# A fused attention and feed-forward kernel: the feed-forward part's copies, last down products and norms in another order, and a scale folded into the weights

## The chip, the cores and the metric

One Trainium2 chip, all 8 cores. Each core computes one of the 8 sequences (256 tokens of width 256) from beginning to end, with no exchange between cores. The metric is the device time in microseconds of the slowest core; lower is better.

## The reference

After a gated delta-rule attention layer with 32 heads (`_L0_attn_ref`, which holds a gated feed-forward block of its own), a second feed-forward block with ternary weights follows. Each of the two is followed by a layer norm over its input plus its output:

```
# end of the attention layer
x = x + o @ wo
h2 = _rmsnorm(x, norm2_w)
ffn = silu(h2 @ w1) * (h2 @ w3) @ w2          # 256 -> 1024 -> 256
return x + ffn
# second block
g = einsum('th,ih->ti', xf, gate_w) * gate_s  # 256 -> 704
u = einsum('th,ih->ti', xf, up_w) * up_s
out = einsum('ti,hi->th', silu(g) * u, down_w) * down_s
# around them
x = _layernorm(x + attn(x)); x = _layernorm(x + ffn(x))
```

Everything is float32. `down_s` has one factor for each of the 256 output columns.

## The kernel before

A core's program has two parts, one behind the other. `attention` takes the first 497 us and is not touched. `feed_forward` is the rest. By then every weight is in SBUF (`ffn_w`, with `down_s` spread over all 128 partitions), `y_sb` holds what the attention layer's feed-forward block starts from (the reference's x + o @ wo), and `x_sb` the layer's input. The part works on two token tiles (n = 0, 1; 128 tokens each) and in two stages: s = 0 is the attention layer's own feed-forward block (8 units of 128 inner columns), s = 1 the ternary one (6 units, the last of 64 columns). The order on each engine is the order in the code; engines meet at semaphores.

*Entry.* ACT squares `y_sb` (L1557), DVE turns the sums into means (L1596) and adds `y_sb` to `x_sb` (L1597), GpSimd takes the power -1/2 (`rs`, L1576), DVE writes `h2` for both tiles (L1600; the profile calls it h). TensorE transposes them (L1522), 128x128 at a time, into the two banks TU. Between such steps it multiplies an identity matrix into a free bank (`keep_warm`, L91: 8 times at the head of a stage, 2 times between the tiles, 3 times behind them); nothing reads these products. I call them fillers. ACT copies the two transposed banks into `hT` (L1562 in stage 0, times norm2_w, a scalar for each partition; L1564 in stage 1).

*Units.* For each unit TensorE multiplies gate and up (L1546: 4 products, each of which shows as two records of 128x256), ACT takes a tanh (L1571), DVE makes `t1` (L1605) and `gT` (L1609), and TensorE multiplies `gT` by the down matrix into one bank for each tile (L1534). The downs of unit f stand in the queue behind the up products of unit f + 2. Behind the last up products of a stage there are three units' downs left, 12 records: unit by unit, and in a unit tile 0, tile 1.

*Norms.* DVE, for tile 0 and then for tile 1: the residual (L1614; in stage 1 it is two steps, times `down_s` at L1616 and plus `x2` at L1618), statistics (L1620), aggregate (L1622), shift by epsilon (L1624), with a drain between each two. GpSimd takes the power (L1580) and DVE writes `x2` or, in stage 1, `fin` (L1627). TensorE transposes `x2` for stage 1, and ACT copies it to `hT`. SP sends each tile of `fin` out (L1511).

Of the kernel before, what the change touches and what calls it, by code (L numbers as in the profile page):

```python
# [39 lines left out]
IK = -(-INTER // P)  # L40
# [1423 lines left out]
def feed_forward(nc, ins, out, ctx, bank, x_sb, y_sb, ident, n2w, powers, ffn_w):  # L1464
# [4 lines left out]
    def sem(name):  # L1469
        return ctx.enter_context(nc.semaphore(name))  # L1470
# [22 lines left out]
    down_mm = sem("down_mm")  # L1493
    var_done, rstd_done, ln_done = sem("var_done"), sem("rstd_done"), sem("ln_done")
    out_done = sem("out_done")

# [6 lines left out]
    def width(s, f):  # L1503
        return LASTI if s == 1 and f == IK - 1 else P

    with nc.Block() as block:  # L1506
        @block.sync
        def _(sp):
            for n in range(TILES):
                sp.wait_ge(ln_done, TILES + n + 1)  # L1510
                sp.dma_start(out[n * P:(n + 1) * P, :], fin[:, n, :]).then_inc(out_done, 16)  # L1511
            sp.wait_ge(out_done, 16 * TILES)

        @block.tensor
        def _(pe):
            for s in range(2):
                src = (h2, x2)[s]
                keep_warm(pe, 8, TG[0], ident)
                for n in range(TILES):
                    pe.wait_ge((h2_done, ln_done)[s], n + 1)  # L1520
                    for k in range(KD):
                        mm = pe.transpose(TU[k][:, n * P:(n + 1) * P], src[:, n, k * P:(k + 1) * P], ident[:, :])  # L1522
                        if n == TILES - 1:
                            mm.then_inc(turned, 1)
                    if n == 0:
                        keep_warm(pe, 2, TG[0], ident)
                keep_warm(pe, 3, TG[0], ident)

                def down(f):

                    pe.wait_ge(gated, before[s] + f + 1)
                    m = width(s, f)
                    for n in range(TILES):
                        mm = pe.matmul(TO[n][:, 0:D], gT[0:m, s, f, n * P:(n + 1) * P], ffn_w[downs[s]][0:m, f, :],  # L1534
                                       start=(f == 0), stop=(f == units[s] - 1))
                        if f == units[s] - 1:
                            mm.then_inc(down_mm, 1)

                pe.wait_ge(hT_done, KD * (s + 1))
                for f in range(units[s]):  # L1540
                    m, u = width(s, f), before[s] + f
                    need(pe, gated, u - 3)
                    for i in range(2):
                        w = ffn_w[ups[s][i]]
                        for k in range(KD):
                            mm = pe.matmul(TG[u % 4][0:m, i * S:(i + 1) * S], w[:, k, f * P:f * P + m], hT[:, s, k, :],  # L1546
                                           start=(k == 0), stop=(k == KD - 1))
                    mm.then_inc(up_mm, 1)
                    if f > 1:
                        down(f - 2)  # L1550
                down(units[s] - 2)
                down(units[s] - 1)

        @block.scalar
        def _(act):
            for n in range(TILES):
                act.activation(sq[:, n, :], y_sb[:, n, :], ACT.Square, accum_out=ssq[:, n:n + 1]).then_inc(ssq_done, 1)  # L1557
            for s in range(2):
                for k in range(KD):
                    act.wait_ge(turned, KD * s + k + 1)  # L1560
                    if s == 0:
                        op = act.activation(hT[:, s, k, :], TU[k][:, 0:S], ACT.Copy, scale=n2w[:, k:k + 1])  # L1562
                    else:
                        op = act.activation(hT[:, s, k, :], TU[k][:, 0:S], ACT.Copy)  # L1564
                    op.then_inc(hT_done, 1)
                for f in range(units[s]):
                    m, u = width(s, f), before[s] + f
                    act.wait_ge(up_mm, u + 1)
                    need(act, gated, u - 1)
                    scale = 0.5 if s == 0 else half_s[0:m, 0, f:f + 1]  # L1570
                    act.activation(th[0:m, u % 2, :], TG[u % 4][0:m, 0:S], ACT.Tanh, scale=scale).then_inc(tanh_done, 1)  # L1571

        @block.gpsimd
        def _(pool):
            pool.wait_ge(ms_done, 1)
            pool.tensor_tensor(rs[:, :], ms[:, :], powers[:, 1, 0:TILES], ALU.pow).then_inc(rs_done, 1)  # L1576
            for s in range(2):
                for n in range(TILES):
                    pool.wait_ge(var_done, TILES * s + n + 1)
                    pool.tensor_tensor(rstd[:, s, n:n + 1], var[:, s, n:n + 1], powers[:, 1, 0:1], ALU.pow).then_inc(rstd_done, 1)  # L1580

        @block.vector
        def _(dve):
            def scales():

                for i, name in enumerate(("gate_s", "up_s")):
                    for m, c in ((P, slice(0, IK - 1)), (LASTI, slice(IK - 1, IK))):
                        if i == 0:
                            dve.tensor_scalar(half_s[0:m, 0, c], ffn_w["gate_s"][0:m, c], 0.5, None, ALU.mult)
                        else:  # L1590
                            dve.tensor_tensor(half_s[0:m, 1, c], half_s[0:m, 0, c], ffn_w["up_s"][0:m, c], ALU.mult)
                    dve.drain()

            scales()
            dve.wait_ge(ssq_done, TILES)
            dve.tensor_scalar(ms[:, :], ssq[:, :], 1.0 / D, EPS, ALU.mult, ALU.add).then_inc(ms_done, 1)  # L1596
            dve.tensor_tensor(x_sb[:, :, :], x_sb[:, :, :], y_sb[:, :, :], ALU.add)  # L1597
            dve.wait_ge(rs_done, 1)
            for n in range(TILES):
                dve.tensor_scalar(h2[:, n, :], y_sb[:, n, :], rs[:, n:n + 1], None, ALU.mult).then_inc(h2_done, 1)  # L1600
            for s in range(2):
                for f in range(units[s]):
                    m, u = width(s, f), before[s] + f
                    dve.wait_ge(tanh_done, u + 1)
                    dve.scalar_tensor_tensor(out=t1[0:m, u % 2, :], in0=th[0:m, u % 2, :], scalar=1.0,  # L1605
                                             in1=TG[u % 4][0:m, 0:S], op0=ALU.add, op1=ALU.mult)
                    dve.drain()
                    scale = 0.5 if s == 0 else half_s[0:m, 1, f:f + 1]
                    dve.scalar_tensor_tensor(out=gT[0:m, s, f, :], in0=t1[0:m, u % 2, :], scalar=scale,  # L1609
                                             in1=TG[u % 4][0:m, S:2 * S], op0=ALU.mult, op1=ALU.mult).then_inc(gated, 1)  # L1610
                for n in range(TILES):
                    dve.wait_ge(down_mm, TILES * s + n + 1)
                    if s == 0:
                        dve.tensor_tensor(res[:, s, n, :], TO[n][:, 0:D], x_sb[:, n, :], ALU.add)  # L1614
                    else:
                        dve.tensor_tensor(res[:, s, n, :], TO[n][:, 0:D], ffn_w["down_s"][:, :], ALU.mult)  # L1616
                        dve.drain()
                        dve.tensor_tensor(res[:, s, n, :], res[:, s, n, :], x2[:, n, :], ALU.add)  # L1618
                    dve.drain()
                    dve.bn_stats(stats[:, s, n, :], res[:, s, n, :])  # L1620
                    dve.drain()
                    dve.bn_aggr(mv[:, s, n, :], stats[:, s, n, :])  # L1622
                    dve.drain()
# [56 lines left out]
```

## Time and profile before

| | |
|---|---|
| time before, median of 2 runs | 552.73 us (551.32 to 554.13) |
| the profiled execution | 551.87 us |
| its span on the slowest core (core 0) | 550.1 us |
| spans of the 8 cores | 542.3 to 550.1 us |
| mean granted TensorE clock of core 0 | 0.955 |
| PE / DVE / ACT / POOL busy over the span | 86% / 73% / 51% / 42% |
| the feed-forward part on core 0 | from 496.85 us on |
| share of the span in the chain that ended last: L1546, L1534 | 5%, 2% |

The page shows one execution, on its slowest core. Its chain runs back from the last instruction, each step to what released it. It goes through TensorE in the units of the feed-forward part, and through DVE, ACT and GpSimd at the entry, between the stages and at the end. The shares of busy time say little here, as nine tenths of the span are the attention part.

### The profile page before, as it was taken

Reading aid. Unit: us, or ns where it says so; the run is one execution under the profiler, and the core shown is the slowest. Engines: PE = TensorE matmul, PEld = TensorE weight load, DVE = VectorE, ACT = ScalarE, POOL = GpSimd, SP = SyncE. Lnnn points to the kernel's source line nnn. Section 1 sums busy time; section 2 is a strip of 40 time slices with the busy share of each in tenths; the row PEclk is TensorE's granted clock in tenths of the full one; section 3 lists DMA queues with packets and bytes.
Section 4 is the critical chain, followed back from the end, with each engine's and each line's share of the span. In section 5 each row is a group of like instructions: output and inputs, shape, how many; then the busy total and the mean of one; then the engine's idle time right before and its main releaser. Section 6 shows DMA issues by size and latency. Waiting matters only on the chain. (4 is left out here: it accounts for less than half of the span.)

```text
span 550.1 us, 26149 instructions; the slowest of 8 cores (542.3 to 550.1 us)
## 1 busy us (share of the span) xinstructions
PE 475.8 (86%) x11158; PEld 386.3 (70%) x11158; DVE 402.9 (73%) x1042; ACT 279.2 (51%) x719; POOL 228.4 (42%) x320
## 2 busy tenths in 40 slices
PE   6956989989888988999888889989889889798995
PEld 5745777777767776777776767777667668687883
DVE  1887769888886789878887798887787866323344
ACT  3723536774735468655563686736363744522110
POOL 3044353454553453545554526554445555210000
PEclk9998889899998899989999998998989999999998
DMA  7994011121212121212131212121100000000000
GB/s 180 280 295 122 12 32 53 31 72 31 71 32 79 33 61 31 71 32 71 32 80 32 62 32 58 34 62 32 60 13 24 4 24 2 4 1 1 0 2 19
DMA packets 23395, 29.79 MB, mean 54 GB/s; under 512 B 4656, under 2 KB 15856, under 8 KB 23280
## 3 DMA queue, kind: packets, MB, share of 16 engines
q1 hardware_dynamic: 23280, 28.11, 18.0%
q8 instruction: 89, 1.46, 1.2%
q14 instruction: 26, 0.21, 0.2%
HBM read 27.84 MB, written 0.26 MB: 51 GB/s over the span
## 5 line engine op out<-in xcount | busy, mean ns | idle before, releaser
L1093 DVE SCALAR_TENSOR_TENSOR conv<-bank,conv_all,conv 128x253 f32<-128x253 f32 (+2 forms) x288 | 124.6, 474 | 8.2 <-ACT conv L824 0.6
L1377 POOL TENSOR_TENSOR ksuf_q<-ksuf_q,totals 128x256 f32<-128x256 f32 x96 | 63.1, 657 | 124.9 <-PE bank L444 97.4
L395 PE MATMUL bank<-hT,w_qkv 128*128 128x256 f32 x384 | 101.3, 410 | 0.6 <-ACT gate_th L915 0.4
L395 PEld LDWEIGHTS bank<-hT,w_qkv 128*128 128x128 f32 x384 | 73.5, 201 | 12.2 <-issue 0.8
L1142 DVE TENSOR_TENSOR kq<-kq,totals 128x512 f32<-128x512 f32 x96 | 71.6, 746 | 4.7 <-PE bank L448 3.6
L860 ACT ACTIVATE X_low<-bank 128x64 f32<-128x64 f32 x64 | 14.4, 224 | 91.4 <-PE bank L517 89.6
L824 ACT ACTIVATE conv<-bank,conv_all 128x256 f32<-128x256 f32 x96 | 40.0, 470 | 32.2 <-PE bank L395 31.7
L444 PE MATMUL bank<-kq,ksuf_q 128*32 128x32 f32 x2560 | 38.4, 200 | 6.6 <-POOL ksuf_q L1377 2.8
L517 PE MATMUL bank<-X_low,IP_low 32*32 32x16 f32 x2048 | 31.3, 182 | 13.8 <-issue 10.0
L444 PEld LDWEIGHTS bank<-kq,ksuf_q 128*32 128x32 f32 x2560 | 29.1, 112 | 16.2 <-issue 8.5
L1161 DVE COPY_PREDICATED low<-masks_low,bank 128x128 f32<-128x128 int32 x80 | 27.6, 345 | 14.9 <-PE bank L444 14.4
L517 PEld LDWEIGHTS bank<-X_low,IP_low 32*32 32x32 f32 x2048 | 24.6, 109 | 19.6 <-issue 13.9
L475 PE MATMUL bank<-X_low,low 32*32 32x16 f32 x2048 | 29.9, 182 | 7.8 <-DVE low L1161 5.6
L91 PE MATMUL bank<-ident 128*128 128x128 f32 x178 | 27.8, 299 | 10.0 <-DMA ident<-in_identity 4.9
L617 PE MATMUL bank<-w_on,z_T 128*128 128x256 f32 x128 | 36.3, 408 | 0.0
L475 PEld LDWEIGHTS bank<-X_low,low 32*32 32x32 f32 x2048 | 23.2, 108 | 17.7 <-issue 8.8
L1377 POOL TENSOR_TENSOR ksuf_q<-ksuf_q,decay 128x256 f32<-128x256 f32 x16 | 17.2, 1076 | 43.5 <-DVE kq L1142 41.4
L1380 POOL TENSOR_TENSOR totals<-totals 128x128 f32<-128x128 f32 (+4 forms) x80 | 33.9, 424 | 0.0
L1210 DVE SCALAR_TENSOR_TENSOR y_sb<-bank,f_norm,y_sb 128x256 f32<-128x256 f32 x64 | 27.9, 478 | 7.9 <-PE bank L617 7.7
L91 PEld LDWEIGHTS bank<-ident 128*128 128x128 f32 x178 | 24.4, 206 | 11.9 <-DMA ident<-in_identity 4.9
L1417 POOL TENSOR_TENSOR X_low<-eye_blocks,gamma 128x128 f32<-128x128 f32 x16 | 11.8, 734 | 46.2 <-DVE gamma L1119 46.2
L1399 POOL TENSOR_TENSOR f_norm<-f_arg,powers 128x4 f32<-128x4 f32 x16 | 19.2, 1203 | 27.0 <-DVE f_arg L1233 27.0
(160 smaller groups left out, 1016.0 us busy)
## 6 DMA issues: line engine op xcount, KB each, us to landing
w_qkv<-in_w_qkv SPq DMA_DIRECT2D x48, 256.0 KB, 3.8
w_o<-in_wo SPq DMA_DIRECT2D x16, 256.0 KB, 2.8
w<-in_w SPq DMA_DIRECT2D x3, 1024.0 KB, 13.2
g_b<-in_g_b SPq DMA_DIRECT2D x16, 128.0 KB, 2.3
f_b<-in_f_b SPq DMA_DIRECT2D x13, 128.0 KB, 4.7
gate_T<-in_gate SPq DMA_DIRECT2D x1, 704.0 KB, 14.7
up_T<-in_up SPq DMA_DIRECT2D x1, 704.0 KB, 10.1
down_T<-in_down SPq DMA_DIRECT2D x1, 640.0 KB, 10.0
```

The source lines that it names most:

```text
L91: pe.matmul(into[:, 0:P], ident[:, :], ident[:, :], start=True, stop=True)
L395: mm = pe.matmul(projected(i, s)[:, e * S:(e + 1) * S], w_qkv[:, s % 2, i, k, e * HD:(e + 1) * HD], hT[:, k, :], start=(k == 0), stop=(k = ...
L444: mm = pe.matmul(ab_view(l)[c:c + BLK, :, n, :], block_cols(ksuf[:, s % 2, :], n, c // BLK), halves_of_two(kq[:, j, :, n * P + c:n * P + c ...
L475: mm = pe.matmul(PB[rows, n * HB:(n + 1) * HB], low[rows, l, n * BLK:(n + 1) * BLK], halves(X_low[rows, s % 2, 0, n * BLK:(n + 1) * BLK], ...
L517: mm = pe.matmul(XTB[rows, n * HB:(n + 1) * HB], IP_low[rows, l - 1, n * BLK:(n + 1) * BLK], halves(X_low[rows, s % 2, 1, n * BLK:(n + 1) ...
L617: mm = pe.matmul(MB[1][:, n * D:(n + 1) * D], z_T[:, chunk(2 * i + n)], w_on[:, i, :], start=True, stop=True)
L824: op = act.activation(conv[:, i, e * S:(e + 1) * S], projected(i, s)[:, e * S:(e + 1) * S], ACT.Copy, scale=conv_all[:, i, head, TAPS - 1: ...
L1093: op = dve.scalar_tensor_tensor(out=acc, in0=projected(i, s)[:, e * S:(e + 1) * S - back], scalar=conv_all[:, i, head, TAPS - 1 - back:TAP ...
L1142: dve.tensor_tensor(view, view, tot.unsqueeze(1).unsqueeze(3).to_broadcast([P, 2, r, m]), ALU.mult).then_inc(kq_up, 1)
L1210: op = dve.scalar_tensor_tensor(out=y, in0=MB[1][:, n * D:(n + 1) * D], scalar=f_norm[:, 2 * i + n:2 * i + n + 1], in1=y, op0=ALU.mult, op ...
L1377: pool.tensor_tensor(view, view, right.unsqueeze(2).to_broadcast([P, right.shape[1], m]), ALU.mult).then_inc(ks_up, 1)
L1380: pool.tensor_tensor(total(s, l + 1), tot[:, :, 0], tot[:, :, 1], ALU.mult).then_inc(total_up, 1)
```

## The change

Five edits, all in `feed_forward`:

- `down_s` is no longer multiplied into the result by DVE (L1616). GpSimd multiplies it into the down matrix in place, in two instructions (128 rows x 5 units x 256, and 64 rows x 256 of the last unit), queued right behind the power that makes `rs`; TensorE waits for them ahead of stage 1's first down.
- Of the two copies of `hT`, ACT makes the first and DVE the second, in both stages. DVE waits for both transposed banks.
- The three fillers behind the transposes become two.
- The downs of a stage's last two units go tile by tile: tile 0 of both units, then tile 1 of both. Each tile's end releases its norm.
- DVE interleaves the two tiles' norms and drains less often.

```diff
-                keep_warm(pe, 3, TG[0], ident)
+                keep_warm(pe, 2, TG[0], ident)
...
                 def down(f):
                     pe.wait_ge(gated, before[s] + f + 1)
+                    if s == 1 and f == 0:
+                        pe.wait_ge(down_scaled, 2)
                     for n in range(TILES):
+                        down_tile(f, n)
...
-                down(units[s] - 2)
-                down(units[s] - 1)
+                last = (units[s] - 2, units[s] - 1)
+                for n in range(TILES):
+                    for f in last:
+                        if n == 0:
+                            pe.wait_ge(gated, before[s] + f + 1)
+                        mm = down_tile(f, n)
+                    mm.then_inc(down_mm, 1)
...
         (scalar)
-                for k in range(KD):
-                    act.wait_ge(turned, KD * s + k + 1)
...
+                act.wait_ge(turned, KD * s + 1)
+                if s == 0:
+                    op = act.activation(hT[:, s, 0, :], TU[0][:, 0:S], ACT.Copy, scale=n2w[:, 0:1])
+                else:
+                    op = act.activation(hT[:, s, 0, :], TU[0][:, 0:S], ACT.Copy)
+                op.then_inc(hT_done, 1)
...
         (gpsimd)
             pool.tensor_tensor(rs[:, :], ms[:, :], powers[:, 1, 0:TILES], ALU.pow).then_inc(rs_done, 1)
+            for m, k0, k1 in ((P, 0, IK - 1), (LASTI, IK - 1, IK)):
+                w = ffn_w["down"][0:m, k0:k1, :]
+                pool.tensor_tensor(w, w, ffn_w["down_s"][0:m, :].unsqueeze(1).to_broadcast([m, k1 - k0, D]), ALU.mult
+                                   ).then_inc(down_scaled, 1)
...
         (vector)
             for s in range(2):
+                dve.wait_ge(turned, KD * (s + 1))
+                if s == 0:
+                    op = dve.tensor_scalar(hT[:, s, 1, :], TU[1][:, 0:S], n2w[:, 1:2], None, ALU.mult)
+                else:
+                    op = dve.tensor_copy(hT[:, s, 1, :], TU[1][:, 0:S])
+                op.then_inc(hT_done, 1)
...
-                    if s == 0:
-                        dve.tensor_tensor(res[:, s, n, :], TO[n][:, 0:D], x_sb[:, n, :], ALU.add)
-                    else:
-                        dve.tensor_tensor(res[:, s, n, :], TO[n][:, 0:D], ffn_w["down_s"][:, :], ALU.mult)
-                        dve.drain()
-                        dve.tensor_tensor(res[:, s, n, :], res[:, s, n, :], x2[:, n, :], ALU.add)
...
+                result(0)
+                dve.drain()
+                dve.bn_stats(stats[:, s, 0, :], res[:, s, 0, :])
+                result(1)
+                dve.drain()
+                dve.bn_aggr(mv[:, s, 0, :], stats[:, s, 0, :])
+                dve.bn_stats(stats[:, s, 1, :], res[:, s, 1, :])
+                dve.drain()
+                shifted(0)
+                dve.bn_aggr(mv[:, s, 1, :], stats[:, s, 1, :])
+                dve.drain()
+                shifted(1)
```

`result(n)` waits for tile n's downs and adds `x_sb` or `x2` to them; `shifted(n)` is the shift of L1624.

## Rows read from the trace of the kernel before

**Rows 1.** Windows: busy us (instructions) by engine, clock, DMA share, GB/s.
```profile
501.40:543.00 41.60, 40.60 (x197) 34.53 (x198) 15.16 (x38) 6.58 (x17) 1.20 (x2) 1.00 0.00 1
```

**Rows 2.** Timeline, entry: start us, us, engine, line, operation [idle before].
```profile
498.04 1.07 POOL L1576 TENSOR_TENSOR f_rs<-f_ms,powers 128x2 f32<-128x2 f32 x1 [5.07 <-DVE f_ms L1596]
499.14 0.62 DVE L1600 TENSOR_SCALAR h<-y_sb,f_rs 128x256 f32<-128x256 f32 x2 [0.59 <-POOL f_rs L1576]
...
499.55 0.44 PE L1522 MATMUL bank<-ident,h 128*128 128x128 f32 x2 [0.65 <-DVE h L1600]
...
500.58 0.84 ACT L1562 ACTIVATE f_hT<-bank,n2w 128x256 f32<-128x256 f32 x2 [2.82 <-PE bank L1522]
```

**Rows 3.** Timeline of the attention part, near 134.7 and 326.5, DVE and POOL.
```profile
134.66 0.65 POOL L1377 TENSOR_TENSOR ksuf_q<-ksuf_q,totals 128x256 f32<-128x256 f32 x1 [1.72 <-PE bank L444]
134.70 1.16 DVE L1142 TENSOR_TENSOR kq<-kq,totals 128x512 f32<-128x512 f32 x1
...
326.26 0.74 POOL L1377 TENSOR_TENSOR ksuf_q<-ksuf_q,totals 128x256 f32<-128x256 f32 x1 [4.84 <-PE bank L444]
...
326.52 1.03 DVE L1077 TENSOR_SCALAR expx<-expx 128x1024 f32<-128x1024 f32 x1
326.96 0.85 POOL L1380 TENSOR_TENSOR totals<-totals 128x128 f32<-128x128 f32 x1
```

**Rows 4.** Groups by form (busy us, mean ns); two lines: ns min/median/max.
```profile
L1386 POOL TENSOR_TENSOR kq<-ksuf_q,decay 128x512 f32<-128x512 f32 x16 | 20.3, 1272 | 19.4 <-ACT ksuf_q L839 19.4
...
L1380 POOL TENSOR_TENSOR totals<-totals 128x8 f32<-128x8 f32 x16 | 3.1, 197 | 0.0
...
L1142 DVE TENSOR_TENSOR kq<-kq,totals x96: 414/692/1168, 38.6 to 477.0; 128x512 f32<-128x512 f32 x80, 128x256 f32<-128x256 f32 x16
...
L1077 DVE TENSOR_SCALAR expx<-expx x8: 650/684/1026, 19.6 to 326.5; 128x1024 f32<-128x1024 f32 x8
```

**Rows 5.** Timeline of the seam between the two stages.
```profile
519.71 2.75 PE L1534 MATMUL bank<-w,gT 128*128 128x256 f32 x12
...
520.82 0.42 DVE L1609 SCALAR_TENSOR_TENSOR gT<-f_t,bank 128x256 f32<-128x256 f32 x1
522.07 0.42 DVE L1614 TENSOR_TENSOR res<-bank,x_sb 128x256 f32<-128x256 f32 x1 [0.83 <-PE bank L1534]
...
523.56 0.55 POOL L1580 TENSOR_TENSOR rstd<-var,powers 128x1 f32<-128x1 f32 x1 [24.45 <-DVE var L1624]
...
525.56 0.41 DVE L1627 TENSOR_SCALAR x<-res,mv,rstd 128x256 f32<-128x256 f32 x1 [0.45 <-POOL rstd L1580]
...
526.40 0.66 ACT L1564 ACTIVATE f_hT<-bank 128x256 f32<-128x256 f32 x2 [6.11 <-PE bank L1522]
```

**Rows 6.** Windows in the attention part, three stretches in succession.
```profile
401.70:405.00 3.30, 1.85 (x73) 1.34 (x68) 3.15 (x9) 3.20 (x9) 1.37 (x2) 1.00 0.00 0
405.10:408.40 3.30, 3.30 (x37) 2.13 (x32) 3.23 (x8) 1.55 (x5) 1.64 (x2) 0.50 0.02 5
408.50:411.90 3.40, 3.28 (x57) 2.59 (x57) 2.49 (x7) 2.20 (x8) 1.13 (x2) 1.00 0.13 39
```

**Rows 7.** Groups by form, feed-forward part: busy us, mean ns.
```profile
L1620 DVE BATCH_NORM_STATS2 stats<-res 128x6 f32<-128x256 f32 x4 | 1.7, 427 | 0.3
...
L1622 DVE BATCH_NORM_AGGREGATE mv<-stats 128x2 f32<-128x6 f32 x4 | 0.7, 182 | 0.3
...
L1624 DVE TENSOR_SCALAR var<-mv 128x1 f32<-128x1 f32 x4 | 0.6, 154 | 0.3
```

**Rows 8.** Timeline of the tail.
```profile
541.51 0.47 DVE L1609 SCALAR_TENSOR_TENSOR gT<-f_t,half_s,bank 64x256 f32<-64x256 f32 x1
542.33 0.73 PEld L1534 LDWEIGHTS bank<-down_T,gT 64*128 64x128 f32 x4 [0.33 <-DVE gT L1609]
543.06 0.42 DVE L1616 TENSOR_TENSOR res<-bank,down_s 128x256 f32<-128x256 f32 x1 [1.08 <-PE bank L1534]
...
547.54 0.41 DVE L1627 TENSOR_SCALAR fin<-res,mv,rstd 128x256 f32<-128x256 f32 x1 [0.43 <-POOL rstd L1580]
```

More of the change, by code:

```diff
@@ L1492, in feed_forward @@
     up_mm, tanh_done, gated = sem("up_mm"), sem("f_tanh_done"), sem("gated")
-    down_mm = sem("down_mm")
+    down_mm, down_scaled = sem("down_mm"), sem("down_scaled")
     var_done, rstd_done, ln_done = sem("var_done"), sem("rstd_done"), sem("ln_done")
@@ L1526, in _, with down_tile @@
                         keep_warm(pe, 2, TG[0], ident)
-                keep_warm(pe, 3, TG[0], ident)
+                keep_warm(pe, 2, TG[0], ident)
+                def down_tile(f, n):
+                    m = width(s, f)
+                    return pe.matmul(TO[n][:, 0:D], gT[0:m, s, f, n * P:(n + 1) * P], ffn_w[downs[s]][0:m, f, :],
+                                     start=(f == 0), stop=(f == units[s] - 1))
                 def down(f):
                     pe.wait_ge(gated, before[s] + f + 1)
-                    m = width(s, f)
+                    if s == 1 and f == 0:
+                        pe.wait_ge(down_scaled, 2)
                     for n in range(TILES):
[L1534 to L1537, printed above, removed]
+                        down_tile(f, n)
                 pe.wait_ge(hT_done, KD * (s + 1))
@@ L1558, in _ @@
             for s in range(2):
-                for k in range(KD):
-                    act.wait_ge(turned, KD * s + k + 1)
-                    if s == 0:
-                        op = act.activation(hT[:, s, k, :], TU[k][:, 0:S], ACT.Copy, scale=n2w[:, k:k + 1])
-                    else:
-                        op = act.activation(hT[:, s, k, :], TU[k][:, 0:S], ACT.Copy)
-                    op.then_inc(hT_done, 1)
+                act.wait_ge(turned, KD * s + 1)
[4 more added lines that the diff above has]
+                op.then_inc(hT_done, 1)
                 for f in range(units[s]):
@@ L1610, in _, with result, shifted @@
                                              in1=TG[u % 4][0:m, S:2 * S], op0=ALU.mult, op1=ALU.mult).then_inc(gated, 1)
-                for n in range(TILES):
+                def result(n):
                     dve.wait_ge(down_mm, TILES * s + n + 1)
-                    if s == 0:
-                        dve.tensor_tensor(res[:, s, n, :], TO[n][:, 0:D], x_sb[:, n, :], ALU.add)
-                    else:
-                        dve.tensor_tensor(res[:, s, n, :], TO[n][:, 0:D], ffn_w["down_s"][:, :], ALU.mult)
-                        dve.drain()
-                        dve.tensor_tensor(res[:, s, n, :], res[:, s, n, :], x2[:, n, :], ALU.add)
[L1619 to L1623, printed above, removed]
-                    dve.tensor_scalar(var[:, s, n:n + 1], mv[:, s, n, 1:2], LN_EPS, None, ALU.add).then_inc(var_done, 1)
+                    dve.tensor_tensor(res[:, s, n, :], TO[n][:, 0:D], (x_sb, x2)[s][:, n, :], ALU.add)
+                def shifted(n):
+                    dve.tensor_scalar(var[:, s, n:n + 1], mv[:, s, n, 1:2], LN_EPS, None, ALU.add).then_inc(var_done, 1)
+                result(0)
[10 more added lines that the diff above has]
+                shifted(1)
                 for n in range(TILES):
```

## The prediction

> **What bounds the kernel now.** I read the views in this order: the page with its chain, the windows of the feed-forward part, its timeline, then the places in the attention part where GpSimd and VectorE work at once. The diff touches only the feed-forward part, the last 53 of 550.1 us. There the chain lies on TensorE, in the gate/up products (L1546) and the down products (L1534). PE is busy 40.60 of the 41.60 us between 501.4 and 543.0, all at full clock (1.00, that is 2.4 GHz) [rows 1]. So the dense stretch is at its bound, and only the seams can change: the entry, the seam between the two stages, and the tail. I go through them in time. What a seam saves or loses arrives at the end in full, since the next products wait for it.
>
> **Entry, the DVE copy.** Now both copies of hT run on ACT: 0.84 us from 500.58 [rows 2], two instructions. After the change ACT does the first; DVE does the second and waits for the second pair of transposes, which I put 0.11 us later. DVE is idle there. A PSUM operation of it with a scalar from memory takes 0.47 us (gT of the tail [rows 8]), so it ends at 501.16 instead of 501.42. **-0.25 us.** The filler matmuls drop from 3 to 2 and are over before that: no cost, no gain. DVE's first unit is queued behind its copy, but its input comes two us later.
>
> **Entry, the multiplication of the matrix.** It looks free: GpSimd has nothing to do from 499.11 to 523.56 [rows 2, 5], and the scaled matrix is first wanted behind the third unit of the second stage, past 527. The doubt is in what starts beside it. GpSimd gets two new instructions directly behind the power that makes rs, with no wait between: 128x1280 and 64x256 elements. The power ends at 499.11 [rows 2], and a queued GpSimd instruction starts within 0.04 us of the end of the one before (326.26 + 0.74 = 327.00, the next at 326.96 [rows 3]). DVE's two h2 instructions, which read and write SBUF alone, start at 499.14 [rows 2]. So GpSimd is first, by 0.03 to 0.07 us.
>
> Such a meeting is in the trace. At 134.66 GpSimd starts, at 134.70 DVE's L1142, which takes 1.16 us for a median of 0.69 [rows 3, 4]; it ends 0.55 us after GpSimd's end, about the time of its own 512 columns, so it has stood until GpSimd was through. At 326.26 GpSimd starts, and L1077, a TENSOR_SCALAR with one SBUF input like h2, takes 1.03 us for a median of 0.68 [rows 3, 4]: the same. GpSimd's next one is stretched in turn (0.85 us for 128 columns at 326.96), so the two take turns.
>
> The Trainium skill has this as a rule (SBUF — State Buffer, section "SBUF: two separate sides"): GpSimd and a VectorE instruction in a two-port mode, or with two SBUF inputs, lock one pair of ports for a whole instruction, and the loser fully blocks. By the rule h2 waits for the multiplication and the sum comes out above the time before; without it, below. The trace agrees, with the 0.34 us by which L1077 is stretched.
>
> How long is the multiplication? No row has 1280 columns. The 128x512 form takes 1.272 us, the 8-column one 0.197 [rows 4]: 0.00213 us for each column between, and 1.272 + 768 x 0.00213 = 2.9 us. The bounds: 2.54 us, two of the 512-column form (1024 columns alone), and 3.18, its time in proportion. I take 2.9, as a fixed part is paid once. So h2[0], which ended near 499.50, ends at 499.11 + 2.9 + 0.2 = 502.2: 2.7 us late. Then GpSimd's second one (256 columns, half of 1.272, some 0.6 us) has its turn, and h2[1] ends near 502.9. PE's fillers stand between the transposes of tile 0 and tile 1 anyway (0.7 us), so tile 1's come near 502.95: also 2.7 late. Both copies and all products are behind them. **+2.7 us** (2.3 to 3.1). If DVE won the race for h2[0], h2[1] would still stand behind the multiplication, and the price is nearly the same.
>
> **Entry, the clock.** PE's eight fillers end 0.65 us ahead of the transposes at 499.55, so at 498.90 [rows 2]. With the delay PE stands from 498.9 to 502.2 and has only transposes and fillers until 503.9. The granted clock has fallen after less: behind a stretch in which PE was busy 1.85 of 3.3 us the next row shows 0.50 (1.2 GHz), and, PE then being busy throughout, the one after it 1.00 again [rows 6]. I expect one fall. It costs only where products are dense: half of whatever part of a fall of 3.3 us lies behind 503.9, so 0 to 1.65 us. I take the middle, **+0.8 us**.
>
> **Seam between the stages.** By tile, tile 0's last down is the 7th and 8th of the 12 records that follow the last up product, where it was the 9th and 10th. At 0.215 us each (12 of them in 2.75 us with the last one's 0.38) PE would reach it at 519.71 + 6 x 0.215 = 521.0, but its gT is finished at 520.82 + 0.42 = 521.24 [rows 5]. So its two records end near 522.0, and today residual 0 starts at 522.07: 0 to 0.05 us gained of the 0.43 that the order promises. Tile 1's last down ends 0.4 us later, at 522.9, when DVE, now doing residual 0 and statistics 0 first, asks for it: hidden. The interleaved steps (residual 0.42, statistics 0.43, aggregate 0.18, shift 0.15 [rows 5, 7], some 0.08 for each drain) put the two shifts' ends near 524.2 and 524.55. GpSimd's power of tile 0 is no longer under tile 1's work, so x2[0] starts some 0.15 us later than today; PE's fillers take that up. x2[1] stays near 525.5, where it was 525.56. The split copy gives another 0.15 (ACT 526.40 to 527.06 now [rows 5]; DVE's half would be over at 526.5 + 0.42). **-0.2 us** (-0.4 to +0.1).
>
> **Tail.** The last gT ends at 541.51 + 0.47 = 541.98, and PE loads its 64-row weights at 542.33 [rows 8], though at 499.55 it followed DVE within 0.05 us: the shape changes from 128 to 64 rows behind a matmul still running. By tile PE has two records less ahead of it, so it can load at 542.03, and residual 0 starts at 543.06 - 0.30 = 542.76. Tile 1 pays: its downs are a 128-row and a 64-row one, two more changes of shape, with records some 0.31 us apart instead of 0.215. It ends at 542.03 + 5 x 0.31 + 0.38 = 544.0. DVE could take residual 1 at 543.5 and waits 0.5 us. From 544.03: residual 0.42, statistics 1 behind aggregate 0 (0.07 + 0.43), aggregate 1 behind shift 0 (0.07 + 0.18), shift 1 0.15, with three drains of 0.08: 545.6. Tile 0's power runs until 545.9 and tile 1's, behind it, until 546.5 (0.55 to 0.6 each, as the 0.55 at 523.56 [rows 5]). fin[1] starts at 546.53 instead of 547.54 [rows 8]; the multiplication by down_s and its drain, 0.5 us for each tile, are in this. **-1.0 us** (-1.5 if tile 1's downs are not late, -0.7 if the powers stretch). The output's transfer follows as before.
>
> **Sum.** -0.25 + 2.7 + 0.8 - 0.2 - 1.0 = +2.05 us. The profiled execution took 551.87 us, 550.1 of it span: the sum gives 553.9. The median of the runs is 0.86 above that execution, and I put the sum on the median: 554.78, so **554.7 us**, no change within the 2% (11 us) that a measurement of this kernel can tell.
>
> **The rivals.**
> - *The ports are held, the clock stays* (17%): 552.73 + 1.25 = 554.0. For it, transposes and fillers may lie so that no stretch is thin enough; against it, 3.3 us without a matmul.
> - *No collision* (17%): 552.73 - 1.45 = 551.3. It needs both h2 to be through before GpSimd reads its first element, 0.6 us behind the power. Against it stand L1077 and L1142.
> - *The clock stays low* (2%), the one way to slower by over 2%: the fall at the entry doesn't end after one stretch. Each us at 1.2 GHz costs half a us, so on top of the 1.25 us of the first rival it takes (11.1 - 1.25) x 2 = 20 of the 41 us; over all of them it gives 552.7 + 1.25 + 20.8 = 574.8. Against it: the row at 408.50, with the clock back while PE was busy all the time [rows 6].
>
> **Numbers.** The forecast has 62%, the rivals 17, 17 and 2, and 2 are left for what I don't see. The range reaches down to the case without collision and up to the forecast's own bounds (block 3.1, clock 1.65: 555.95), with half a us of scatter beyond each, as the two runs lie 1.4 to either side: 550.8 to 556.5. Faster by over 2%: 1%, within: 97%, slower: 2%.
>
> **What would show it.** In the changed kernel: one h2 taking near 3 us instead of 0.35 and ending just after GpSimd's 128x1280 instruction; tile 1's transposes near 503; a granted clock of 0.50 in a row between 501 and 507; PE waiting for the last gT in both stages; in the tail DVE waiting 0.5 us for tile 1's downs. I am wrong if h2 keeps its 0.35 us, if the multiplication takes under 2 us, or if the last gT doesn't gate tile 0.

## The result, and the profile after

The changed kernel took 555.63 us (median of 43 runs) against 551.9 us for the kernel before (42 runs): ratio 1.0052, interval 1.003 to 1.0073, so 2.9 us more. The ratio leaves out the executions in which the chip was in a second, slower state; the plain medians lie 3.7 us apart. The forecast of 554.7 us (the sum itself gave 554.78) stood on a median of 552.73, a ratio of 1.0037; the range held the time and the sign was right. The difference is far below 2%, but it is there, and the trace shows where it comes from.

For that I use a second measure. The attention part differs between the cores of one execution, by 8 us in the profiled one of the kernel before and by 14 in that of the changed kernel; the feed-forward part does not: from ACT's first square to a core's last instruction it takes 53.2 to 53.3 us on each of the 8 cores of the kernel before. In the changed kernel it takes 54.3 us on cores 1 and 3, 55.3 to 55.8 on cores 4, 0 and 2, and 56.7 to 56.8 on cores 5, 6 and 7. I call this "the part", and times in it count from its start. In the profiled execution core 7 was the slowest:

```profile
core 7: 552.9 us, clock 0.946
```

Its entry, in the timeline (start us, us, engine, line, ..., [idle before]), answers to [rows 2]:

```profile
496.06 0.42 ACT L1566 ACTIVATE f_sq<-y_sb 128x256 f32<-128x256 f32 x1 [5.87 <-PEq L280]
...
497.08 0.69 DVE L1609 TENSOR_TENSOR x_sb<-x_sb,y_sb 128x512 f32<-128x512 f32 x1
497.25 1.07 POOL L1584 TENSOR_TENSOR f_rs<-f_ms,powers 128x2 f32<-128x2 f32 x1 [5.07 <-DVE f_ms L1608]
498.30 3.60 POOL L1587 TENSOR_TENSOR down_T<-down_T,down_s 128x1280 f32<-128x1280 f32 x2
498.36 3.70 DVE L1612 TENSOR_SCALAR h<-y_sb,f_rs 128x256 f32<-128x256 f32 x2 [0.59 <-POOL f_rs L1584]
...
501.38 0.69 PE L1522 MATMUL bank<-ident,h 128*128 128x128 f32 x2 [3.26 <-DVE h L1612]
...
502.71 0.63 PE L1522 MATMUL bank<-ident,h 128*128 128x128 f32 x2
...
503.17 0.47 ACT L1570 ACTIVATE f_hT<-bank,n2w 128x256 f32<-128x256 f32 x1 [6.20 <-PE bank L1522]
503.38 0.48 DVE L1616 TENSOR_SCALAR f_hT<-bank,n2w 128x256 f32<-128x256 f32 x1 [1.33 <-PE bank L1522]
...
503.99 7.04 PE L1550 MATMUL bank<-f_hT,w 128*128 128x256 f32 x24
```

and the two h2 and the two multiplications by their lines (ns: min/median/max, two of each):

```profile
L1612 DVE TENSOR_SCALAR h<-y_sb,f_rs x2: 812/1888/2964, 498.4 to 501.2; 128x256 f32<-128x256 f32 x2
L1587 POOL TENSOR_TENSOR down_T<-down_T,down_s x2: 770/1823/2876, 498.3 to 501.1; 128x1280 f32<-128x1280 f32 x1, 64x256 f32<-64x256 f32 x1
```

The new GpSimd instructions start at 498.30, h2 at 498.36. The first h2 takes 2.96 us where it took 0.35, and ends 0.14 us behind GpSimd's first; the second takes 0.81. The first transposes start at 501.38, 5.31 us into the part, where they stood at 2.70. On a core whose clock stays at 1.00 the first up product starts at 7.06 instead of 4.62. On core 7 it starts at 7.92, for the clock has fallen (windows: stretch, its length, busy us of PE, PEld, DVE, ACT, POOL, clock, DMA share, GB/s):

```profile
496.80:500.20 3.40, 1.31 (x12) 1.12 (x11) 2.60 (x3) 0.17 (x2) 2.95 (x2) 1.00 0.00 0
500.50:503.90 3.40, 2.52 (x12) 2.52 (x12) 2.04 (x3) 0.47 (x1) 1.40 (x2) 0.50 0.00 0
504.00:507.30 3.30, 3.30 (x9) 2.67 (x9) 0.00 (x0) 0.00 (x0) 0.00 (x0) 0.50 0.02 5
507.40:510.60 3.20, 3.20 (x16) 2.82 (x15) 1.61 (x4) 0.77 (x2) 0.00 (x0) 1.00 0.00 0
```

After the stretch with 1.31 us of PE work come two at 0.50 (1.2 GHz), the second of them dense: 9 records of up products in 3.30 us where the next row, at 1.00 (2.4 GHz), has 16 in 3.20. The seam between the stages (answers to [rows 5]) and the tail ([rows 8]):

```profile
523.82 3.15 PE L1532 MATMUL bank<-w,gT 128*128 128x256 f32 x12
...
524.93 0.42 DVE L1627 SCALAR_TENSOR_TENSOR gT<-f_t,bank 128x256 f32<-128x256 f32 x1
525.40 1.16 PEld L1532 LDWEIGHTS bank<-w,gT 128*128 128x128 f32 x6 [0.53 <-DVE gT L1627]
526.14 0.42 DVE L1632 TENSOR_TENSOR res<-bank,x_sb 128x256 f32<-128x256 f32 x1 [0.79 <-PE bank L1532]
...
528.31 1.07 POOL L1592 TENSOR_TENSOR rstd<-var,powers 128x1 f32<-128x1 f32 x2 [26.41 <-DVE var L1636]
...
530.50 0.42 DVE L1618 COPY f_hT<-bank 128x256 f32<-128x256 f32 x1 [0.68 <-PE bank L1522]
...
530.98 1.13 PE L1550 MATMUL bank<-f_hT,gate_T 128*128 128x256 f32 x4
```

```profile
545.38 0.47 DVE L1627 SCALAR_TENSOR_TENSOR gT<-f_t,half_s,bank 64x256 f32<-64x256 f32 x1
545.90 0.29 PEld L1532 LDWEIGHTS bank<-down_T,gT 64*128 64x128 f32 x2 [0.47 <-DVE gT L1627]
546.53 0.30 PEld L1532 LDWEIGHTS bank<-down_T,gT 128*128 128x128 f32 x2 [0.33 <-issue]
546.64 0.42 DVE L1632 TENSOR_TENSOR res<-bank,x 128x256 f32<-128x256 f32 x1 [0.79 <-PE bank L1532]
...
547.16 0.29 PEld L1532 LDWEIGHTS bank<-down_T,gT 64*128 64x128 f32 x2 [0.33 <-issue]
547.89 0.42 DVE L1632 TENSOR_TENSOR res<-bank,x 128x256 f32<-128x256 f32 x1 [0.33 <-PE bank L1532]
...
549.20 1.04 POOL L1592 TENSOR_TENSOR rstd<-var,powers 128x1 f32<-128x1 f32 x2 [19.82 <-DVE var L1636]
...
549.77 0.92 DVE L1652 TENSOR_SCALAR fin<-res,mv,rstd 128x256 f32<-128x256 f32 x2 [0.33 <-POOL rstd L1592]
```

At 525.35 the last gT of stage 0 ends, and 0.05 us later PE loads it: it has waited, as the idle 0.53 us of its weight loads says. In the tail one can see the shape alternate: 64 rows at 545.90, 128 at 546.53, 64 at 547.16, with 0.33 us of idle before the latter two, and residual 1 following only at 547.89. Seam by seam, on a core at full clock:

| | before | after | forecast |
|---|---|---|---|
| start of the part to the first up product | 4.62 | 7.06 | 7.07 (2.7 - 0.25 more) |
| last gT of stage 0 to the first product of stage 1 | 5.87 | 5.63 | -0.2 |
| last gT of stage 1 to fin[1] | 5.56 | 4.43 | 4.55 |
| the part | 53.24 | 54.33 | 54.5 |
| fall of the clock on top of it | 0 | 0 to 2.47 | 0 to 1.65 |

### The profile page after: what moved, and what is told of

It reads as the page before. It is cut to its first block and busy times, and to the rows that moved or that the text cites. A ratio compares the mean times of both kernels' runs of the same rounds, so it can differ in the third digit from the quotient of the medians.

```text
span 552.9 us, 26136 instructions; the slowest of 8 cores (538.6 to 552.9 us)
## 1 busy us (share of the span) xinstructions
PE 480.6 (87%) x11154; PEld 389.9 (71%) x11154; DVE 404.5 (73%) x1042; ACT 278.6 (50%) x717; POOL 230.9 (42%) x322
## 5 line engine op out<-in xcount | busy, mean ns | idle before, releaser
L1377 POOL TENSOR_TENSOR ksuf_q<-ksuf_q,totals 128x256 f32<-128x256 f32 x96 | 64.5, 672 | 121.6 <-PE bank L444 95.4
L1142 DVE TENSOR_TENSOR kq<-kq,totals 128x512 f32<-128x512 f32 x96 | 69.7, 726 | 4.3 <-PE bank L448 3.5
L1380 POOL TENSOR_TENSOR totals<-totals 128x128 f32<-128x128 f32 (+4 forms) x80 | 31.8, 398 | 0.0
```

Of the source, the lines that this page charges most:

```text
L1142: dve.tensor_tensor(view, view, tot.unsqueeze(1).unsqueeze(3).to_broadcast([P, 2, r, m]), ALU.mult).then_inc(kq_up, 1)
L1377: pool.tensor_tensor(view, view, right.unsqueeze(2).to_broadcast([P, right.shape[1], m]), ALU.mult).then_inc(ks_up, 1)
L1380: pool.tensor_tensor(total(s, l + 1), tot[:, :, 0], tot[:, :, 1], ALU.mult).then_inc(total_up, 1)
```

## The experiments

I read all runs by the part. Where no time of the kernel is given, the run was executed once; those single times, 548.02 to 556.85 us, say little, as the attention part scatters by more than the edits are worth.

**The multiplication behind h2** (e1_late).

```diff
             pool.tensor_tensor(rs[:, :], ms[:, :], powers[:, 1, 0:TILES], ALU.pow).then_inc(rs_done, 1)
+            pool.wait_ge(h2_done, TILES)
             for m, k0, k1 in ((P, 0, IK - 1), (LASTI, IK - 1, IK)):
```

> The changed kernel, but GpSimd waits for both h2 before it multiplies the down matrix. I read each run by the length of the feed-forward part on a core, from ACT's first square to the last instruction: 53.2 us on all 8 cores before, 54.3 to 56.8 after. Theory (the multiplication holds the ports, and the rest of the change saves 1.4 us): h2 takes 0.35 us each, no fall of the clock at the entry, and the part takes 51.8 us on every core, 1.4 less than before; the kernel about 551.3 by the record's 552.73, ratio 0.997. Rival (the multiplication slows DVE whenever it runs, or the other edits cost something too): above 53.2.

The part takes 51.64 to 51.65 us on all eight cores. h2 is back at 0.35 us each, and the clock stays:

```profile
499.60 1.07 POOL L1584 TENSOR_TENSOR f_rs<-f_ms,powers 128x2 f32<-128x2 f32 x1 [5.07 <-DVE f_ms L1609]
500.70 0.61 DVE L1613 TENSOR_SCALAR h<-y_sb,f_rs 128x256 f32<-128x256 f32 x2 [0.59 <-POOL f_rs L1584]
...
501.39 3.57 POOL L1588 TENSOR_TENSOR down_T<-down_T,down_s 128x1280 f32<-128x1280 f32 x2 [0.73 <-DVE h L1613]
...
502.25 0.48 DVE L1617 TENSOR_SCALAR f_hT<-bank,n2w 128x256 f32<-128x256 f32 x1 [0.94 <-PE bank L1522]
...
502.79 4.15 PE L1550 MATMUL bank<-f_hT,w 128*128 128x256 f32 x18
```

The kernel took 549.17 against 552.19 us: ratio 0.9949, 0.9915 to 0.9984. The 1.6 us of the part are 0.9971, inside that interval; the rest of the difference is not explained by the part and I make nothing of it. So one wait turns the change from a loss of 1.1 to 3.6 us into a gain of 1.6, and the multiplication itself, run behind both h2, costs nothing. DVE has one instruction beside it, the copy of hT, which reads PSUM and takes its usual 0.48 us; the first t1 comes at 505.24, when GpSimd is through.

**The folding alone** (e2_fold_alone): the kernel before, with GpSimd's two instructions behind the power, the wait ahead of the first down, and DVE's multiplication taken out.

```diff
+            for m, k0, k1 in ((P, 0, IK - 1), (LASTI, IK - 1, IK)):
+                w = ffn_w["down"][0:m, k0:k1, :]
+                pool.tensor_tensor(w, w, ffn_w["down_s"][0:m, :].unsqueeze(1).to_broadcast([m, k1 - k0, D]), ALU.mult
+                                   ).then_inc(down_scaled, 1)
...
-                    if s == 0:
-                        dve.tensor_tensor(res[:, s, n, :], TO[n][:, 0:D], x_sb[:, n, :], ALU.add)
-                    else:
-                        dve.tensor_tensor(res[:, s, n, :], TO[n][:, 0:D], ffn_w["down_s"][:, :], ALU.mult)
-                        dve.drain()
-                        dve.tensor_tensor(res[:, s, n, :], res[:, s, n, :], x2[:, n, :], ALU.add)
+                    dve.tensor_tensor(res[:, s, n, :], TO[n][:, 0:D], (x_sb, x2)[s][:, n, :], ALU.add)
```

> The kernel before with the folding of down_s alone: GpSimd multiplies the matrix right behind the power, DVE's multiplication in the norm is gone; copies, fillers, downs and norms as before. Theory: first up product 2.7 us later than before (at 7.3 us of the part instead of 4.62), the tail 1.0 us shorter (two multiplications with their drains), so 54.9 us on the cores whose clock stays, up to 57.4 where it falls, as many as in the changed kernel. Rival (the delay needs the other edits, such as DVE's copy): 52.2 us on every core.

54.95 us on core 3, the only one whose clock stays; 55.8 to 57.3 on the others. The first up product comes at 7.30 us there. The last gT to fin[1] takes 4.56 us instead of 5.56. The folding alone makes both: 2.68 us lost at the entry, 1.0 won in the tail.

```profile
498.97 3.60 POOL L1581 TENSOR_TENSOR down_T<-down_T,down_s 128x1280 f32<-128x1280 f32 x2
499.03 3.69 DVE L1606 TENSOR_SCALAR h<-y_sb,f_rs 128x256 f32<-128x256 f32 x2 [0.59 <-POOL f_rs L1578]
```

**The multiplication in slices** (e3_split).

```diff
-            for m, k0, k1 in ((P, 0, IK - 1), (LASTI, IK - 1, IK)):
+            for m, k0, k1 in [(P, k, k + 1) for k in range(IK - 1)] + [(LASTI, IK - 1, IK)]:
```

> The changed kernel with the multiplication as six instructions of 256 columns instead of one of 1280 and one of 256. Theory (DVE and GpSimd take turns, each for one whole instruction): h2[0] waits for one instruction (0.6 us), h2[1] for the second, so the entry is 1.0 to 1.2 us later than with e1_late's edit instead of 2.7, the clock stays, and the part takes 52.9 us. Rival (GpSimd keeps the ports as long as its queue is full): as the changed kernel, 54.3 and more.

52.17 us on all cores, 0.52 more than e1_late; I had said 1.0 to 1.2 more, 52.9 us. h2 takes 0.81 us each time:

```profile
504.19 4.24 POOL L1587 TENSOR_TENSOR down_T<-down_T,down_s 128x256 f32<-128x256 f32 x6
504.25 1.54 DVE L1612 TENSOR_SCALAR h<-y_sb,f_rs 128x256 f32<-128x256 f32 x2 [0.59 <-POOL f_rs L1584]
```

The turns are as expected, one instruction each, but I had counted both waits in full. Each h2 is 0.46 us longer, not 0.6, and the transposes of tile 1 stand behind the fillers anyway, so of the second wait only 0.07 us shows. This is the control for the size: the same work in the same place costs 2.7 us as one instruction and 0.5 in six.

**Fillers through the wait** (e4_fillers).

```diff
-                keep_warm(pe, 8, TG[0], ident)
+                keep_warm(pe, (20, 8)[s], TG[0], ident)
```

> The changed kernel with 20 fillers instead of 8 at the head of the first stage, which fill PE's wait for h2. Theory (what the slower cores lose beyond 1.1 us is the fall of the clock after PE's wait): h2 still takes 2.96 us, the clock stays at 1.00 through the entry on all cores and the part takes 54.3 us on each of them. Rival (the loss comes from somewhere else, such as GpSimd's or DMA's timing): the cores still differ by up to 2.5 us.

54.33 to 54.39 us on all eight cores, with h2[0] still at 2.97 to 2.99:

```profile
495.90:499.20 3.30, 2.70 (x25) 2.51 (x24) 3.30 (x2) 0.00 (x0) 3.30 (x2) 1.00 0.02 5
499.30:502.60 3.30, 3.17 (x20) 2.73 (x19) 0.78 (x2) 0.47 (x1) 0.14 (x1) 1.00 0.00 0
```

So what cores lost beyond 1.1 us was the fall of the clock, all of it: 0.9 to 1.4 us where one row showed 0.50, 2.4 to 2.5 us on the three cores where two did.

**GpSimd busy without a stream** (e5_powers).

```diff
+            for i in range(3):
+                pool.tensor_tensor(scratch[:, i, :], powers[:, 0, :], powers[:, 1, :], ALU.pow)
             pool.wait_ge(h2_done, TILES)
```

> As e1_late (the multiplication behind h2), but right behind the power for rs GpSimd does three more powers of 128x4 elements into a scratch tile, 1.0 us each, so that it is as busy beside h2 as in the changed kernel, with a long calculation on few elements. Theory (DVE is held by the ports that a streaming instruction keeps, not by GpSimd being busy): h2 takes 0.35 us each, the part 51.6 us as e1_late. Rival (any GpSimd instruction queued ahead holds DVE): h2[0] 1.0 us or more, the part 52.3 to 54.3.

```profile
496.82 2.95 POOL L1587 TENSOR_TENSOR scratch<-powers 128x4 f32<-128x4 f32 x3
496.88 0.61 DVE L1616 TENSOR_SCALAR h<-y_sb,f_rs 128x256 f32<-128x256 f32 x2 [0.59 <-POOL f_rs L1585]
```

GpSimd works for 2.95 us from 496.82, h2 starts 0.06 us later and takes its usual 0.61 for both. The part: 51.66 us. A busy GpSimd alone is not the cause.

**h2 on ACT** (e13_h2_on_act), the multiplication where the change put it.

```diff
+            act.wait_ge(rs_done, 1)
+            for n in range(TILES):
+                act.activation(h2[:, n, :], y_sb[:, n, :], ACT.Copy, scale=rs[:, n:n + 1]).then_inc(h2_done, 1)
...
-            dve.wait_ge(rs_done, 1)
-            for n in range(TILES):
-                dve.tensor_scalar(h2[:, n, :], y_sb[:, n, :], rs[:, n:n + 1], None, ALU.mult).then_inc(h2_done, 1)
```

> The changed kernel with the multiplication where it is, right behind the power, but h2 written by ACT, which has nothing else to do then. Theory (GpSimd's stream holds up VectorE's instructions on SBUF alone, not the reading of y_sb by others): ACT's two h2 take 0.4 to 0.5 us each beside the multiplication, the first up product comes at 4.4 to 4.6 us of the part, and the part takes 51.7 to 51.9 us with no fall of the clock. Rival (whoever reads y_sb or writes SBUF waits for GpSimd): h2 near 3 us on ACT too, the part 54 us or more.

```profile
492.19 3.58 POOL L1590 TENSOR_TENSOR down_T<-down_T,down_s 128x1280 f32<-128x1280 f32 x2
492.25 0.91 ACT L1569 ACTIVATE h<-y_sb,f_rs 128x256 f32<-128x256 f32 x2 [1.38 <-POOL f_rs L1587]
```

ACT writes both in 0.91 us under the running multiplication, the first up product comes at 4.53, and the part takes 51.8 us on the cores whose clock stays at 1.00. ACT does not wait where DVE did.

**The downs by unit** (e6_by_unit): e1_late with the old order.

```diff
-                for n in range(TILES):
-                    for f in last:
-                        if n == 0:
-                            pe.wait_ge(gated, before[s] + f + 1)
-                        mm = down_tile(f, n)
-                    mm.then_inc(down_mm, 1)
+                for f in last:
+                    pe.wait_ge(gated, before[s] + f + 1)
+                    for n in range(TILES):
+                        mm = down_tile(f, n)
+                        if f == last[1]:
+                            mm.then_inc(down_mm, 1)
```

> As e1_late, with the last two units' downs in the old order, unit by unit, in both stages. Theory (tile 0 is gated by the last gT, so the order gives little; in the tail it costs tile 1 two changes of shape): residual 0 of stage 0 starts 0.83 us behind the last gT instead of 0.79, in the tail residual 0 starts 1.08 instead of 0.79 us behind it but residual 1 at 1.95 instead of 2.05; the part takes 51.6 us, within 0.15 of e1_late. Rival (the order by tile brings the 0.43 us of a down at each seam): 52.2 to 52.5.

51.5 us, 0.14 less than by tile. At the seam both orders give 5.63. In the tail residual 0 starts 1.08 us behind the last gT and residual 1 0.84 later, at 1.92, where by tile they start at 0.79 and 2.04:

```profile
538.99 0.47 DVE L1628 SCALAR_TENSOR_TENSOR gT<-f_t,half_s,bank 64x256 f32<-64x256 f32 x1
539.81 0.73 PEld L1532 LDWEIGHTS bank<-down_T,gT 64*128 64x128 f32 x4 [0.33 <-DVE gT L1628]
540.54 0.42 DVE L1633 TENSOR_TENSOR res<-bank,x 128x256 f32<-128x256 f32 x1 [1.08 <-PE bank L1532]
...
541.38 0.41 DVE L1633 TENSOR_TENSOR res<-bank,x 128x256 f32<-128x256 f32 x1
```

Beside interleaved norms the order by tile is worth nothing in stage 0 and costs 0.14 us in stage 1.

**The norms one after the other** (e7_serial): e1_late with `result(n)`, statistics, aggregate and `shifted(n)` for one tile and then the other, a drain between each two.

> As e1_late, with the norms one after the other as before, in place of the interleaved ones. From the runs so far: serial norms need 3.48 us from residual 0 to the start of fin[1] (the fold alone), interleaved ones 3.64 (the changed kernel), as interleaving delays tile 0's power, and tile 1's then queues behind it on GpSimd. Theory: the interleaving costs 0.15 us at the seam and in the tail, so the part takes 51.3 us. Rival (it saves what it was made for, a few tenths at each): 51.8 or more.

On the cores whose clock stays at 1.00 (2 to 5) the part takes 51.56 to 51.58 us, 0.08 less. It falls apart into 5.71 us at the seam, 0.08 more than interleaved, and 4.27 in the tail, 0.15 less. So I had half of it wrong. In stage 0 interleaved x2[1] starts at 28.20 us of the part, one after the other at 28.44: residual 1 can start 0.86 us behind residual 0 there, and tile 0's delay is covered by fillers. Of these 0.24 us 0.08 reach the first product, as tile 1's transposes stand behind fillers too. In the tail tile 1's downs come only 1.25 us behind residual 0, nothing is left to gain, and the delay of tile 0's power is passed on to tile 1's.

The four combinations of the two orders, which differ otherwise only ahead of the last gT, tell more than either run. From the last gT to fin[1]:

| | norms one after the other | interleaved |
|---|---|---|
| downs by unit | 4.56 (e2_fold_alone) | 4.28 (e6_by_unit) |
| downs by tile | 4.27 (e7_serial) | 4.42 (e1_late) |

Each edit alone saves 0.28 to 0.29 us in the tail, and both together save 0.14. Residual 1 starts 2.41 us behind the last gT in e2_fold_alone, 1.92 with the interleaving alone, 2.12 with the order by tile alone and 2.04 with both: each brings it forward, and they do not add up.

**Both copies on ACT** (e10_no_split): e1_late with ACT's loop over k as before and no copy on DVE.

> As e1_late, with both copies of hT on ACT again. Theory: the split saves 0.25 us at the entry (first up product at 4.38, without it 4.62) and 0.15 at the seam (5.63, without it 5.78 from the last gT to the first product of stage 1), so the part takes 52.0 us. Rival (the third filler set the entry, or x2 sets the seam): no difference at one of the two.

52.01 us: 4.62 to the first product again (0.24 more) and 5.75 at the seam (0.12 more). The split is worth 0.36 us.

**The narrow unit first** (e9_narrow_first): e1_late with stage 1's units in the order 5, 0, 1, 2, 3, 4 on TensorE, ACT and DVE.

```diff
+    seq = (list(range(FK)), [IK - 1] + list(range(IK - 1)))
...
-                for f in range(units[s]):
-                    m, u = width(s, f), before[s] + f
+                for q in range(units[s]):
+                    f = seq[s][q]
+                    m, u = width(s, f), before[s] + q
```

> A version that should beat both: as e1_late, and stage 1 computes its narrow unit (64 columns) first instead of last, so that the last downs by tile need no change of shape; norms interleaved. Theory: in the tail residual 0 starts 0.79 us behind the last gT and fin[1] 3.26 later (as x2[1] in the other stage, where no shape changes), 4.05 us instead of 4.43, and one more change of shape in the middle of the stage costs 0.2: the part takes 51.4 us, ratio to the kernel before 0.995 to 0.997. Rival (changes of shape cost nothing, tile 1's late down comes from the order): 51.6, as e1_late.

Where the clock stays the tail is 4.04 us, 0.39 less, but the units take 0.42 longer: the last gT comes at 45.06 us instead of 44.64, against 0.2 that I had allowed. The part takes 51.67 us, as e1_late; nothing is won. The kernel's ratio, 0.9998 (0.9956 to 1.004), can't tell it from no change to the kernel before. This run showed something else. On cores 4 to 7 the part took 57.8 to 58.1 us (the same windows view, core 4 and then core 0):

```profile
505.00:535.00 30.00, 29.74 (x124) 23.86 (x123) 9.90 (x27) 3.81 (x9) 1.07 (x2) 0.81 0.00 1
505.00:535.00 30.00, 29.04 (x143) 23.80 (x141) 12.05 (x31) 4.76 (x11) 1.06 (x2) 1.00 0.00 1
```

**The addition behind h2** (e14_best, e15_before_add_late). The power for rs takes 1.07 us [rows 2], beside DVE's addition of y_sb to x_sb. The same ports would explain that too, with the roles changed. e15 moves that addition in the kernel before; e14 moves it in e6_by_unit, and GpSimd's multiplication behind the transposes, out of the addition's way.

```diff
-            dve.tensor_tensor(x_sb[:, :, :], x_sb[:, :, :], y_sb[:, :, :], ALU.add)
             dve.wait_ge(rs_done, 1)
             for n in range(TILES):
                 dve.tensor_scalar(h2[:, n, :], y_sb[:, n, :], rs[:, n:n + 1], None, ALU.mult).then_inc(h2_done, 1)
+            dve.tensor_tensor(x_sb[:, :, :], x_sb[:, :, :], y_sb[:, :, :], ALU.add)
... (gpsimd, e14 alone)
-            pool.wait_ge(h2_done, TILES)
+            pool.wait_ge(turned, KD)
```

> The kernel before with that addition behind h2, and nothing else. Theory: power 0.71 us, the part 52.9 us instead of 53.24. Rival: 53.24.

> The version that the runs point to: e6_by_unit, with DVE's addition of y_sb to x_sb behind h2 instead of ahead of it, and the multiplication behind the transposes. The addition has two SBUF inputs and takes 0.69 us just when GpSimd starts the power for rs, which takes 1.07 us there and 0.71 at the same form elsewhere (L1449). Theory (the same ports, the other way round: GpSimd waits for DVE): the power takes 0.71 us, everything behind it comes 0.36 us earlier, the first up product at 4.02 us of the part, and the part takes 51.15 us, 2.1 less than before, on the cores at full clock; ratio about 0.996. Rival (the two lengths of the power have another cause): 51.5.

```profile
503.36 0.69 POOL L1576 TENSOR_TENSOR f_rs<-f_ms,powers 128x2 f32<-128x2 f32 x1 [5.07 <-DVE f_ms L1596]
504.09 0.62 DVE L1599 TENSOR_SCALAR h<-y_sb,f_rs 128x256 f32<-128x256 f32 x2 [0.81 <-POOL f_rs L1576]
...
504.62 0.68 DVE L1600 TENSOR_TENSOR x_sb<-x_sb,y_sb 128x512 f32<-128x512 f32 x1
```

The power takes 0.69 us, 0.38 less. In the changed kernel it runs beside the addition for 0.52 us (497.25 to 497.77), so it loses a part of that time and not all of it; how is not shown. The part of the kernel before then takes 52.86 to 52.89 us on the cores at full clock, 0.37 less, by moving one instruction. e14's part takes 51.13 to 51.21 us there, 2.1 less than before, and 51.7 to 52.3 on four cores that spent 6 us at 0.81. The kernel took 548.58 against 550.56 us: ratio 0.997, interval 0.994 to 1.0. It is the best part of all that were run; over the whole kernel the interval reaches up to no change, and whether it beats e1_late there isn't settled. In e14 GpSimd's multiplication also lies beside a t1 of DVE (502.73 on core 2, inputs from SBUF and PSUM), which takes its usual 0.42 us.

## Why the prediction was right, and where it missed

*The dense stretch is at its bound.* Held: first product to last gT, with the seam between the stages taken off, is the same 34.6 us in before and after on cores at full clock.

*Entry, the multiplication.* Held in cause and size: GpSimd first by 0.06 us, 2.88 us for 1280 columns (said 2.9), then h2[0], then GpSimd's second, then h2[1]; the first product at 7.06 us of the part where e1_late has 4.38, so +2.68. e1_late, which moves it, e3_split, which slices it, e5_powers, which keeps GpSimd busy in another way, and e13_h2_on_act, which gives h2 to ACT, leave no other cause that I can name. It is DVE's SBUF-only instruction that waits for a streaming GpSimd instruction, to its end within 0.2 us. The rival of no collision falls. By the Trainium skill (SBUF — State Buffer, section "SBUF: two separate sides") the loser of the shared ports fully blocks for one whole instruction; the trace agrees, with 2.96 us for h2[0] beside the one of 1280 columns and 0.81 beside one of 256, though h2[0] ends 0.14 us behind GpSimd's record and takes 0.35 by itself.

*Entry, the copy.* -0.24 us by e10_no_split, said -0.25.

*Entry, the clock.* This term was mis-sized. I took 0.8 us from a fall that lasts for one row, and it was 0 on two cores, 0.9 to 1.4 on three and 2.4 to 2.5 on three, 1.4 in the mean. The step that failed is "I expect one fall", with the row at 408.50 as its ground: there PE was dense when the clock had fallen, and the clock came back. Here a row of transposes and fillers with gaps followed (2.52 of 3.40 us at 0.50 on core 7), and the clock stayed down for the next row, into the dense products. That the gaps are the reason is argued and not shown: the trace of the kernel before, which I had, has two falls of two rows among the eleven of its slowest core's attention part, and one of them begins with a dense row:

```profile
77.40:80.80 3.40, 3.40 (x104) 3.26 (x104) 1.67 (x4) 2.40 (x6) 2.19 (x4) 0.50 0.02 5
80.80:84.10 3.30, 3.30 (x103) 2.97 (x102) 2.07 (x5) 1.11 (x2) 2.46 (x2) 0.50 0.68 203
84.20:87.50 3.30, 3.30 (x59) 2.64 (x59) 2.98 (x11) 1.32 (x5) 0.37 (x1) 1.00 0.12 40
```

So the length of a fall was open before the change was run, and one row was the shorter of the two that the trace offered. On the changed kernel's cores the transposes and fillers themselves also ran slower, by up to 0.86 us until the first product (7.92 for 7.06), which I had priced at nothing. The kernel ends when its slowest core does, and a core with 2.5 us extra is the more likely to be that one; that is the direction of the 0.8 us between forecast (+2.05) and measurement (+2.9), though the interval of the latter, 1.7 to 4.0, holds both. That the total came out so near is in part luck: the other terms gave +1.1 us where I had +1.25, and the clock +1.4 where I had +0.8.

*Seam.* Said -0.2, was -0.24. The gate on the last gT bound as said. Of its parts, the split copy gave 0.12 (said 0.15), the interleaving 0.08 (said 0.05), the order by tile nothing; 0.04 are left over. The step behind the 0.05 was off: x2[1] started 0.27 us earlier behind the last gT, where I had 0.06, and most of it was lost behind the fillers.

*Tail.* Said -1.0, was -1.13. Residual 0 came 0.79 us behind the last gT and residual 1 at 2.04, as said; DVE waited 0.33 us for it, where I had 0.5, and the two powers took 1.04 us together, where I had 0.55 to 0.6 for each. The folding alone gives -1.0: e2_fold_alone has it with the old downs and norms, and by tile and interleaved add 0.13 together, half of what either gives alone.

*The clock stays low*, the rival to over 2%: not seen at 0.50. But a clock of 0.81 with PE dense, as in e9, cost the part 6 us, more than every edit here; e15, without any multiplication on GpSimd, shows that clock too, so it is not the folding that brings it.

## What to carry to other kernels

An idle engine is not a free engine: before giving GpSimd a long elementwise instruction, look at which DVE instructions with SBUF operands alone start beside it, and put it where DVE reads PSUM or stands idle, or slice it, so that a wait is for a short one. Price a new wait on TensorE's feeder twice, once for its length and once for the clock afterwards, and count the thin stretch behind the wait into it. And an order that frees a tile earlier gains nothing if the tile's last operand is late; read first what the engine waits for there. Try two edits at one seam alone and together, as here the second took back half of what the first had given.

## What the runs showed of the hardware that I had not expected

- The clock's fall outlasts the gap. With PE back at transposes and fillers (2.52 us busy in a row of 3.40) it stayed at 0.50 for a second row on three cores; on three others it fell for one row and on two not at all, in the same program. 12 more fillers in the gap kept it at 1.00 on all cores (e4_fillers).
- A granted clock of 0.81, between the two levels, held from some 10 us into the part to its tail on four of the eight cores in e7, e9 and e13, and for about 6 to 8 us on four cores in e14 and two in e15. Each time it began 10 us or more into the part, behind dense rows. In e9 the four were cores 4 to 7; in e7 cores 0, 1, 6 and 7, with cores 2 to 5 at 1.00; in e13 cores 2, 3, 6 and 7; in e14 cores 0 to 3, and in e15 cores 0 and 1. The part then takes 57.6 to 58.6 us instead of 51.6 to 51.8. In the part of the profiled executions of before and after no core shows it. The Trainium skill (TensorE: Matmul & The Clock Gate, section "Part 1: The HAM clock gate") tells of a limit of 13/16 of the clock that takes all four cores of a die when three of them run dense matmuls; the level agrees with the row's 0.81, and so do the four cores of e9 and e14, but e7 and e13 have two cores of each die and e15 has two cores alone. What sets it off was not tried.
- A change between 64 and 128 rows of weights behind a running matmul leaves 0.33 us of idle before the load, where loads of one shape follow each other without any; behind an idle PE the load comes 0.05 us after its operand.
- DVE holds GpSimd up too: the power for rs takes 1.07 us beside DVE's addition with two SBUF inputs and 0.69 without it, though it reads only two columns. The other way round powers of 1.0 us did not lengthen h2 (e5_powers).
